# Attention of an adaLN transformer block: two slots of the software pipeline issued as one TensorE step, with a reordered setup

**Profiler page.** How to read it: one execution, slowest core, us unless ns; L and a number is a source line. 1 busy time by engine, 2 the same in 40 slices (tenths; PEclk the granted TensorE clock), 3 DMA queues, 4 the chain that set the end, 5 groups by cost and what they waited for, 6 DMA issues and landing times.

```text
span 1117.9 us, 13984 instructions
## 1 busy us (share of the span) xinstructions
PE 1068.5 (96%) x4977; PEld 763.5 (68%) x4977; DVE 499.0 (45%) x1178; ACT 373.2 (33%) x696; POOL 414.6 (37%) x323
## 2 busy tenths in 40 slices
PE   4899998998999998998999999999999999999998
PEld 3678786444444544442778888888888888888886
DVE  4756673765766765760572222222222222222222
ACT  4533423454555554555475111111111111111110
POOL 1334433233223343223247543444254344425310
PEclk9899999898999998999999999999999999999999
DMA  8364545543544633523401010100101010010013
GB/s 338 106 207 115 177 137 180 121 101 88 132 98 99 141 96 86 121 51 104 156 1 57 1 57 1 57 0 0 56 0 56 0 56 0 0 57 1 1 38 113
DMA packets 33493, 89.58 MB, mean 80 GB/s; under 512 B 8208, under 2 KB 8992, under 8 KB 28448
## 3 DMA queue, kind: packets, MB, share of 16 engines
q1 hardware_dynamic: 27760, 61.10, 17.1%
q10 hardware_dynamic: 5680, 27.79, 10.6%
HBM read 63.18 MB, written 21.11 MB: 75 GB/s over the span
## 4 chain that ended last, share of the span: by engine, by line
PE 83%; DMA 7%; ACT 2%; DVE 2%; POOL 2%; SPq 2%; issue 1%; ACTq 0%; DVEq 0%; POOLq 0%
PE wide L727 31%; PE bank L741 16%; PE bank L584 11%; PE wide L508 7%; PE wide L561 6%; PE bank L538 4%; PE bank L524 3%; PE wide L538 2%; DMA wo_st<-wo_dram 2%; PE bank L692 2%; DMA o_rec<-rec_scr 2%; DMA o_cols<-x_cols 1%; DMA qk_scr<-roped_lo 1%; DMA dens<-x_cols 1%; DMA wqkv_st<-wqkv_dram 1%
## 5 line engine op out<-in xcount | busy, mean ns | idle before, releaser
L880 ACT ACTIVATE probs<-wide 128x512 f32<-128x512 f32 x288 | 156.8, 594 | 105.5 <-PE wide L561 104.3
L1390 POOL TENSOR_TENSOR hid_lo<-hidden,hid_hi 128x1024 fp32r<-128x1024 f32 x32 | 76.8, 2399 | 285.8 <-ACT hid_hi L960 285.8
L1204 DVE TENSOR_TENSOR hidden<-wide,hidden 128x512 f32<-128x512 f32 x64 | 44.2, 691 | 302.9 <-PE wide L727 288.2
L584 PE MATMUL bank<-probs,v_all 128*33 128x512 f32 (+3 forms) x768 | 158.7, 516 | 6.6 <-POOL probs L1287 6.6
L956 ACT ACTIVATE hidden<-wide 128x512 f32<-128x512 f32 x64 | 38.2, 598 | 339.5 <-PE wide L727 335.4
L727 PE MATMUL wide<-h_hi,w_gu_hi 128*128 128x512 f32 x512 | 137.2, 390 | 0.3 <-ACT hidden L956 0.3
L727 PE MATMUL wide<-h_hi,w_gu_lo 128*128 128x512 f32 x512 | 136.9, 389 | 0.0
L727 PE MATMUL wide<-h_lo,w_gu_hi 128*128 128x512 f32 x512 | 136.9, 389 | 0.0
L561 PE MATMUL wide<-qk 98*128 98x512 f32 (+3 forms) x384 | 120.5, 370 | 10.7 <-ACT probs L880 9.1
L1210 DVE TENSOR_TENSOR x_res<-bank,x_res 128x512 f32<-128x512 f32 x128 | 88.5, 692 | 85.6 <-PE bank L741 85.6
L1287 POOL TENSOR_SCALAR_AFFINE_SELECT probs<-probs 128x512 f32<-128x512 f32 (+1 forms) x80 | 44.0, 550 | 184.9 <-ACT probs L880 184.5
(11 more groups left out here) (135 smaller groups left out, 1476.8 us busy)
## 6 DMA issues: line engine op xcount, KB each, us to landing
qk<-qk_scr ACTq DMA_DIRECT2D x45, 512.0 KB, 7.4
wffn_st<-wffn_dram SPq DMA_DIRECT2D x8, 1536.0 KB, 6.2
qk_scr<-roped_hi SPq DMA_DIRECT2D x32, 256.0 KB
qk_scr<-roped_lo SPq DMA_DIRECT2D x32, 256.0 KB
x_t<-x_dram SPq DMA_DIRECT2D x16, 256.0 KB, 6.3
wmod_sb<-wmod_b_dram SPq DMA_DIRECT2D x2, 2048.0 KB, 9.4
o_cols<-x_cols SPq DMA_DIRECT2D x64, 64.0 KB, 2.1
o_rec<-rec_scr SPq DMA_DIRECT2D x16, 256.0 KB
```

What stands on the lines that cost most here:

```text
L584: inst = nc.tensor.matmul(bank[half][64 * u:64 * u + DH + 1, q:q + width], v_all[:, v0:v0 + DH + 1], probs[slot % NPB][:, u * TC + c:u * T ...
L880: nc.scalar.activation(probs[slot % NPB][:, u * TC:(u + 1) * TC], exp_bank[n % NW], ACT.Exp).then_inc(exp_done, 1)
L1204: nc.vector.tensor_tensor(hidden[:, seg], wide[1][:, seg], hidden[:, seg], ALU.mult).then_inc(gated, 1)
L1390: pool.tensor_tensor(hid_lo[p][:, :], hidden[:, :], hid_hi[p][:, :].bitcast(F32), ALU.subtract).then_inc(hid_lo_done, 1)
```

**Old kernel.**

- time, median of 3: 1119.8 us (1116.14 to 1122.65)
- the profiled execution's own time: 1119.61 us
- its span in the trace: 1117.9 us
- mean granted TensorE clock: 0.977
- TensorE busy: 1068.5 us (96%)
- VectorE, ScalarE, GpSimd busy: 499.0, 373.2, 414.6 us
- chain that ended last: TensorE's share: 83%
- value products (L584), busy: 158.7 us, x768
- transposed scores (L561), busy: 120.5 us, x384
- maxima pieces (L538), busy, first group: 91.4 us, x240

**Computes.**

```python
mod = (_silu(L0_c) @ L0_wmod).reshape(L0_c.shape[0], 6, 1, -1)
sa, ca, ga, sb, cb, gb = (mod[:, 0], mod[:, 1], mod[:, 2], mod[:, 3], mod[:, 4], mod[:, 5])
ga = (2 * (ga >= 0) - 1) * jnp.maximum(jnp.abs(ga), 0.25)
gb = (2 * (gb >= 0) - 1) * jnp.maximum(jnp.abs(gb), 0.25)
h = _layernorm(x, axis=-1) * (1 + ca) + sa
x = x + ga * _L0_attn_ref(h, wq, wk, wv, wo)      # RoPE, causal softmax attention
h = _layernorm(x, axis=-1) * (1 + cb) + sb
x = x + gb * _L0_ffn_ref(h, w_gate, w_up, w_down) # (silu(h Wg) * (h Wu)) Wd
# inside attention
attn = jnp.where(causal, jnp.einsum('bhqd,bhkd->bhqk', q, k) * scale, -jnp.inf)
out = jnp.einsum('bhqk,bhkd->bhqd', jax.nn.softmax(attn, axis=-1), v)
```

**Modification.** Attention: TensorE's loop goes over steps of two slots. A step issues the four transposed score products of the next two slots with single maxima pieces between them, then the rest of the pieces, then the value products of both slots, one right behind the other. As before, the value product of a slot comes two slots behind its transposed scores. The plan of the maxima pieces starts one slot earlier, and some work of GpSimd and ScalarE on the outputs and on `wo` is planned some slots later.

Setup: the modulation weights are loaded ahead of the q, k, v weights; ScalarE takes all four square roots before it rounds the first weight; TensorE turns the sine table after the modulation columns and not before the modulation rows, into another PSUM tile; VectorE splits the q weight later; and the first projection waits for its low parts only where it comes to use them. Nothing of the arithmetic changes.

```diff
-MAX_PLAN = {1: (1, (5, 5, 5, 5, 4), 6), 2: (7, (4, 4, 4, 3, 3, 3, 3), 14)}
+MAX_PLAN = {1: (0, (5, 5, 5, 5, 4), 5), 2: (6, (4, 4, 4, 3, 3, 3, 3), 13)}
 for _pair in range(3, NPAIR):
-    MAX_PLAN[_pair] = (NS * (_pair - 1) - 3, (3,) * 8, NS * (_pair - 1) + 5)
+    MAX_PLAN[_pair] = (NS * (_pair - 1) - 4, (3,) * 8, NS * (_pair - 1) + 4)
-RECIP_AFTER, LOAD_AFTER, DIVIDE_AFTER, HIGH_AFTER, LOW_AFTER = 3, 6, 10, 11, 12
-WO_IN, WO_GATE, WO_STEP = (3, GP * NS + 3), 3, 7
+RECIP_AFTER, LOAD_AFTER, DIVIDE_AFTER, HIGH_AFTER, LOW_AFTER = 3, 6, 13, 14, 15
+WO_IN, WO_GATE, WO_STEP = (3, GP * NS + 3), 5, 9
...
             load_x(3)
+            sp.dma_start(wmod_sb[:, :], wmod_a[:, :]).then_inc(wmod_in, 16)
             for w in range(3):
                 seg = slice(w * NF * D, (w + 1) * NF * D)
                 sp.dma_start(wqkv_st[:, seg], wqkv[:, seg]).then_inc(wqkv_in[w], 16)
-                if w == 0:
-                    sp.dma_start(wmod_sb[:, :], wmod_a[:, :]).then_inc(wmod_in, 16)
...
                 for ww, a in ((wqkv_hi, h1_hi), (wqkv_lo, h1_hi), (wqkv_hi, h1_lo)):
+                    if k == 0 and n == NF:
+                        pe.wait_ge(wqkv_lo_done, 1)
+                    if k == 0 and n == 2 * NF:
+                        pe.wait_ge(lo_done, 2)
+                        pe.wait_ge(lv_done, 2)
...
-            pe.wait_ge(table_out, 1)
-            turn_table(sin_x, wide[0])
             mod_row_sums(1)
             pe.wait_ge(sel_done, 1)
             mod_columns(1)
-            pe.wait_ge(table_out, 2)
+            pe.wait_ge(mod_done, 1)
+            turn_table(sin_x, wide[1])
+            pe.wait_ge(table_out, 1)
             pe.wait_ge(wqkv_hi_done, 1)
-            pe.wait_ge(wqkv_lo_done, 1)
...
-            for slot in range(NSLOT + LAG):
-                items = max_items(slot)
-                for item in items[0:1]:
+            for first in range(0, NSLOT, 2):
+                items = max_items(first) + max_items(first + 1)
+                turned = turn_pair(first)
+                for n in range(2):
+                    if turned is None:
+                        for item in items[n:n + 1]:
+                            score(*item)
+                    if first + 2 < NSLOT:
+                        score_t(first + 2, n)
+                if turned is not None:
+                    turn_maxima(turned)
+                rest = items if turned is not None else items[2:]
+                for n in range(2):
+                    for item in rest[n:n + 1]:
+                        score(*item)
+                    if first + 3 < NSLOT:
+                        score_t(first + 3, n)
+                for item in rest[2:]:
                     score(*item)
-                if 0 < slot and slot + 1 < NSLOT:
-                    score_t(slot + 1, 0)
-                for item in items[1:2]:
-                    score(*item)
-                if 0 < slot and slot + 1 < NSLOT:
-                    score_t(slot + 1, 1)
-                for item in items[2:3]:
-                    score(*item)
-                if slot >= LAG:
-                    weigh_values(slot - LAG)
-                for item in items[3:]:
-                    score(*item)
-                turned = turn_pair(slot)
+                weigh_values(first)
+                weigh_values(first + 1)
+                turned = turn_pair(first + 1)
                 if turned is not None:
                     turn_maxima(turned)
...
-            std_of(0, 1)
-            std_of(1, 2)
+            for i in range(4):
+                std_of(i % 2, i + 1)
+            take_table(0)
+            take_rows(1)
             high_w(0)
-            std_of(0, 3)
-            std_of(1, 4)
-            take_table(0)
-            take_table(1)
-            take_rows(1)
...
             high_h(3)
+            take_table(1)
             high_w(1)
...
-            low_w(0)
             dve.wait_ge(mod_mm, 1)
...
             modulate_v(3)
+            low_w(0)
             low_v(1)
```

More of the change, by code:

```diff
@@ L615, in _ @@
                     pe.wait_ge(hi_done, 4 * (c + 1))
-                    pe.wait_ge(lo_done, low_by_pool(4 * c + 3) if c else 2)
-                    if c == 0:
-                        pe.wait_ge(lv_done, 2)
+                    after(pe, lo_done, c and low_by_pool(4 * c + 3))
                 items = first_items(st)
@@ L644, in _ @@
                 if st in (1, 4):
+                    pe.wait_ge(table_out, 2)
                     pe.wait_ge(mod_done, 1 + (st == 4))
@@ L832, in take_table @@
                 act.wait_ge(table_t, w + 1)
-                nc.scalar.activation((cos_t, sin_t)[w][:, :], wide[0][:, :], ACT.Copy).then_inc(table_out, 1)
-            std_of(0, 1)
-            std_of(1, 2)
-            high_w(0)
-            std_of(0, 3)
-            std_of(1, 4)
-            take_table(0)
-            take_table(1)
-            take_rows(1)
+                nc.scalar.activation((cos_t, sin_t)[w][:, :], wide[w][:, :], ACT.Copy).then_inc(table_out, 1)
+            for i in range(4):
+                std_of(i % 2, i + 1)
+            take_table(0)
+            take_rows(1)
+            high_w(0)
             act.wait_ge(mod_done, 1)
```

**Predicted.** The prediction took TensorE to bound attention and everything behind the setup. From 1119.8 us it took 17 us net for the steps and 4 us for the setup, giving about 1099 us, range 1089 to 1114.

**After the run.** Run time went down by 2.4%.

The kernel after takes 1092.0 us (median of 6, 1089.7 to 1096.6) against 1119.8 us for the kernel before in the same series. That is the median of five executions; a sixth took 5458.8 us and is left out. The ratio is 0.976 with a 95% interval of 0.972 to 0.980, so the kernel is about 27 us faster. The forecast of 1099 us, range 1089 to 1114, held the time.

The account below looks back on a forecast made before the run.

Parts of the forecast that it names:

- TensorE bounds attention, its idle time is small: In attention TensorE was said to bound the kernel, with little idle time and slots about 2.3 us apart.
- the lower clock in some stretches: In some stretches of attention the granted clock fell; this could move the result some microseconds either way.
- steps of two slots save 21 us by fewer changes, 17 net: In attention, one group of value products fewer per two slots: 21 us over 72 steps, less 4 us for maxima pieces.
- The price of a change: TensorE between score and value products: 0.34 us for the first piece behind, not 0.23; another 0.1 us going in.
- the estimated 0.3: In attention, one group of value products fewer in two slots was to save about 0.3 us.
- the 0.05 that was taken off: Six clumped maxima pieces on three banks: 0.05 us a step taken off for the sixth piece of wide steps, 4 us.
- the setup gives 4 us: Ahead of the first projection, the shorter setup chain was to gain 4 us that last to the end.
- The strongest way to the other side: clumping makes TensorE wait: In attention, 0.7 us more wait per step: 50 us lost against 25 gained, about 1145 us; chance of slower 0.07.

**Why the time was right and its account mostly wrong.**

**The main cause.** The kernel is faster because of its two lines of constants. They alone, on the kernel before, give 1092.3 us for 1120.0, a ratio of 0.977 (0.971 to 0.982), and the whole change has 0.976 (0.972 to 0.980). With those two lines put back, the rest of the change takes 1122.9 us, ratio 1.001 (0.998 to 1.005). They set how many slots after its load GpSimd multiplies a tile of `wo`, and how many slots after its copy it divides an output. In the kernel before both came too early: GpSimd stood in its queue on a DMA (27.0 us in six places for `wo`, 18.2 us for the outputs and reciprocals of the division), and behind that stood the clearing of probabilities and, by way of ScalarE's rounding, the exponentials. TensorE waited 6.6 us for the first and 9.1 us for the second. Each line alone gives about half: the division's distances 0.989, those of `wo` 0.988. The Trainium skill, "TensorE: Matmul & The Clock Gate", section "Architectural detail: the array is 16× 32×32, not 1× 128×128", says that ScalarE and VectorE take their instructions strictly first in, first out, and GpSimd as well for each of its cores; the traces agree: GpSimd stood 7.47 us on `wo`, until 266.1 us, while the probabilities to be cleared had been ready since 259.9 us.

**Why 16 us of waits are worth 26.** The wait costs once more behind itself. In the kernel before TensorE stood 3.4 us at 266 us, and in the 10 us from 270 on its mean granted clock was 0.75, so it worked part of them at the lower of its two levels, 1.2 GHz for 2.4. The interval between the two copies of outputs around this wait took 14.4 us, against 8.4 us with the new distances alone, where the stretch from 270 us has a clock of 1.00. These are 6.0 us for a wait of 3.4, and 0.25 of 10 us lost to the clock is an estimated 2.5 us more, which makes 5.9. Over the attention from 250 to 480 us the mean clock rose from 0.96 to 1.00. I estimate that this is worth 0.04 of 230 us, 9 us, which with the 16 us of waits gives 25 us.

**Step: TensorE bounds attention, its idle time is small.** Right as an average and wrong as a guide. The idle was 16 us in a few places, and the prediction took it as too small to matter. It did see the lower clock in some stretches, and booked it as a doubt of some microseconds either way, where it was the trace of those waits. It had the new distances in its diff and gave them no term: this is the term that was missing, 26 us by the ratio of those two lines alone.

**Step: steps of two slots save 21 us by fewer changes, 17 net.** The price of a change was right, but what stands against it was mis-sized, and on net nothing is left that the runs can tell from zero. The kernel after with the old loop takes 1091.6 us, ratio 0.975 (0.971 to 0.980), the same as with the new one.

The price: 18 steps of the kernel after, beside the same work in the kernel with the new distances alone, all at the full clock, show from start to start 1.85 us for a pair of value products (16 of the 18 pairs) where two single ones took 1.97. With single value products, a product of 512 columns took 0.33 us ahead of one and 0.34 us behind one, where it takes 0.23 elsewhere. One group fewer is worth 0.12, 0.10 and 0.11 us, or 0.33 us a step for the estimated 0.3.

It was paid back in two ways. First, 18 slots took 38.3 us for 39.1, which is 0.1 us a step saved, so some 0.23 us a step went into longer distances between the products of the clump, for the 0.05 that was taken off. In one step the last piece but one, of 256 columns, took 0.50 us to the next start for 0.12, because the piece behind it waited until VectorE had read one of the three banks. The trace names this wait in nine places of attention, 2.2 us in all; that the rest of the longer distances has the same cause is not shown. Second, at the start of attention TensorE stood 5.09 us for the maxima of pair 1, which are turned just one step ahead of their use, with a lower clock behind it: 8.0 us against the kernel before between the first two copies of outputs. This wait had no term. With these maxima turned in the middle of that step and not at its end, and their pieces in four slots for five, the time was 1087.4 us, ratio 0.971 (0.967 to 0.975), against 0.976 (0.972 to 0.980). In the profiled executions the steps saved 4.7 us where nothing stood, from the second copy of an output to the last (278.0 us for 282.7 with the old loop), which is less than the 8.0 us lost ahead of it.

**Step: the setup gives 4 us.** About right in size at its place: the first projection starts at 26.4 us for 30.9, and the first transposed score at 177.9 for 181.1. The setup alone took 1116.9 us, 3 us less by medians, and its interval of 0.996 to 1.002 does not tell it from nothing.

**The strongest way to the other side: clumping makes TensorE wait.** This happened, in a milder form. With the steps alone on the kernel before the time was 1131.0 us, ratio 1.008 (1.005 to 1.012): TensorE waited 19.9 us for exponentials instead of 9.1, and 5.4 us for the maxima of pair 1. The prediction priced this way as 0.7 us of waits in each of 72 steps; here the waits for exponentials came in ten places, and most stand behind the queues that the old distances held. With the steps put in by themselves the forecast of faster would have been wrong.

So the forecast was near because 26 us that it did not see stand where it had counted 17 us that are not there. That the time fell into its range is luck.

**What stays open.** In the profiled executions the kernel with the new distances alone is 5.5 us ahead at the first copy of an output and 31.7 us at the last, so 26.2 us come in between, where the held queues are. The 5.5 us are not explained: from 190 to 210 us the clock was 0.82 and 0.67 in the kernel before and 1.00 with the new distances, and no wait of TensorE in the trace goes with it. With either of the two lines alone the first copy came only 1.4 us ahead, and the kernel before by itself spread from 1113.5 to 1128.9 us, so this may be a difference between executions. The maxima of pair 1 go to their place as two DMAs of 8 KB each. They landed 1.8 us after their issue in the kernel before and in seven of the eight variants, and after 2.9 and 5.2 us in the kernel after and 2.5 and 5.5 us with the steps alone. So the plan by itself accounts for only part of the 5.09 us: with the same loop and plan and the old distances, where they landed in 1.8 us, TensorE stood 1.74 us there. What holds them in those two was not tried. The Trainium skill, "DMA: Bandwidth & Descriptors", section "Issuing engines are not separate DMA queues", says that DMAs started by different engines end up on the same 16 DMA engines and interleave; in both slow cases ScalarE started to load the next q and k, three DMAs of 512 KB, less than 0.1 us behind the second of them, but so it did in the kernel before, where they landed in 1.8 us, so this alone does not explain it.

**What to carry to other kernels.**

Before the work of the bounding engine is reordered, follow each of its waits back through the queue of the engine that released it: here the cause was an instruction that nobody needs soon, which stood on a DMA ahead of one that was needed at once. Lengthening the planned distance between a load and its use cost nothing that these runs show, and it freed everything behind it: two lines of constants gave all that the change gave, and without them the reordering was worth nothing. Look also for what an idle spell costs behind itself, in the granted clock of the next stretch.

**What the runs showed of the hardware.**

A wait of 3.4 us of TensorE at 266 us of the kernel before cost 6.0 us, as its mean granted clock was 0.75 in the 10 us from 270 on; matmuls of 512 columns then stood 0.43 us apart and not 0.23. A second value product right behind another shares little with it: the pair takes 1.85 us, the single one 0.98. Going from the score products to the value product and back costs about 0.1 us each way at the full clock: a product of 512 columns takes 0.33 us ahead of a value product and 0.34 us behind one, for 0.23.
